# Cross attention: the place of the next row tile's projection part in VectorE's slot

## The edit

DVE's slot consists of the maximum of pair i + 1, its reciprocal and scaling (`normalise`), and step i of the next tile's `front`. The change moves `front` ahead of `normalise`. The slots in which DVE's `front` has work beside a `normalise` are 1, 3, 4, 5 and 6; 15 of the 16 row tiles weave in a next tile. The result of the tile before (slot 0) now comes after `front` of slot 0, which is empty on DVE. Nothing else is changed.

```diff
                 def slot(b, u, i, has):
                     if i + 1 < NP_:
                         row_max(b, u, i + 1)
+                    if has(1):
+                        front(b + 1, 1 - u, i)
+                    if i + 1 < NP_:
                         normalise(b, i + 1)
                     if i == 0 and has(-1):
                         result(b - 1)
-                    if has(1):
-                        front(b + 1, 1 - u, i)
                     if i == NP_ - 1:
```

## What the kernel has to compute

```python
q = rms_norm((draft @ Wq.T).reshape(b, draft_len, 16, 128), q_norm_w)
kv_in = concatenate([context, draft])
k = rms_norm((kv_in @ Wk.T).reshape(b, total_len, 4, 128), k_norm_w)
v = (kv_in @ Wv.T).reshape(b, total_len, 4, 128)
q = rope(q, draft_pos); k = rope(k, full_pos)        # x*cos + rotate_half(x)*sin
k, v = repeat(k, 4), repeat(v, 4)                    # 16 heads
probs = softmax(q @ k.T * SCALE)
x = layernorm(x + (probs @ v) @ Wo.T)
```

## Where the time went without the edit

| | before |
|---|---|
| median of 3 runs | 2337.67 us (2333.59 to 2338.26) |
| the profiled execution: its time, its span | 2335.67 us, 2333.9 us |
| PE, DVE, ACT, POOL busy in the whole span | 73%, 55%, 39%, 30% |
| cross attention, first to last maximum (L1701) | 1074.7 to 1822.9 us |
| one row tile (first maximum to that of the next tile) | 1360.69 to 1408.71 us |
| DVE, one query part (L1659, L1660, twice L1662) | 0.68, 0.68, 0.74 us |
| DVE, the key part of both halves (L1659 to L1686) | 1374.21 to 1378.79 us |
| ACT, two exponentials with their sums (L1612) | 1352.16 to 1353.37 us |
| ACT, the squares of one query quarter (L1577) | 0.59 us |
| POOL, the power of the query norms (L1783) | 2.90 us, straight after the last query sum |

### Profiler output for the unedited kernel

One profiled execution on the slowest core, in us unless ns is written; L12 is line 12 of the kernel. 1 busy time (PEld: TensorE's weight loads), 2 busy tenths in 40 slices (PEclk: granted clock), 3 DMA queues, 4 the chain that ended last, 5 costly groups with the idle time before them and its releaser, 6 DMA issues. The chain is left out here.

```text
span 2333.9 us, 30938 instructions
## 1 busy us (share of the span) xinstructions
PE 1712.4 (73%) x8242; PEld 1110.6 (48%) x8263; DVE 1286.3 (55%) x2797; ACT 898.7 (39%) x2804; POOL 701.1 (30%) x672
## 2 busy tenths in 40 slices
PE   5667678354333548878899898989898887888875
PEld 3445433242111236654565555655565654555543
DVE  3887689759543455546556665566656231222245
ACT  4555500332122128864444454444544312222311
POOL 0232165104222430014333333343333064000074
PEclk9888889556555669999999999999999788999998
DMA  2110700000111210020000000000010422222232
GB/s 93 34 45 34 300 0 0 15 18 27 36 41 41 63 46 12 11 102 10 5 8 7 4 4 4 7 7 4 4 43 0 136 97 93 80 81 81 77 104 82
DMA packets 68335, 108.38 MB, mean 46 GB/s; under 512 B 9819, under 2 KB 55515, under 8 KB 67547
## 3 DMA queue, kind: packets, MB, share of 16 engines
q1 hardware_dynamic: 58563, 83.26, 10.5%
q0 software_dynamic: 8704, 23.08, 3.1%
q10 hardware_dynamic: 1008, 1.31, 0.2%
HBM read 60.04 MB, written 41.29 MB: 43 GB/s over the span
## 5 line engine op out<-in xcount | busy, mean ns | idle before, releaser
L1612 ACT ACTIVATE x_prob<-x_s,x_nb,x_rs 128x256 f32<-128x256 f32 x256 | 142.4, 560 | 272.8 <-DVE x_nb L1703 272.6
L494 ACT ACTIVATE a_prob<-a_ps_s,a_nmax 128x128 f32<-128x128 f32 x512 | 180.8, 391 | 0.5 <-DVE a_nmax L584 0.5
L1757 POOL TENSOR_TENSOR x_qr<-x_own,x_other 128x512 f32<-128x512 f32 x64 | 81.0, 1266 | 265.4 <-DVE x_other L1662 265.4
L2184 POOL DMA_INDIRECT m_got<-moe_out,m_slot_u x64 | 62.2, 972 | 288.4 <-DMA moe_out<-m_ysb 262.4
L1522 PE MATMUL x_s<-x_kT,x_qT 128*128 128x256 f32 x512 | 144.1, 408 | 0.0
L1533 PE MATMUL x_p<-ident,x_prob 128*128 128x128 f32 x512 | 83.5, 288 | 70.5 <-DVE x_prob L1711 70.5
L2116 DVE TENSOR_TENSOR m_h<-m_bank,m_sl 128x176 f32<-128x176 f32 x79 | 27.0, 342 | 193.8 <-ACT m_sl L2062 193.8
L1470 PE MATMUL x_F<-w_x_wq,x_xT 128*128 128x512 f32 x256 | 132.1, 642 | 0.1
L1540 PE MATMUL x_o<-x_pT,x_v 128*128 128x512 f32 x256 | 123.8, 606 | 6.3 <-ACT x_pT L1620 6.3
L1533 PEld LDWEIGHTS x_p<-ident,x_prob 128*128 128x128 f32 x512 | 63.5, 147 | 121.8 <-DVE x_prob L1711 87.4
L1924 PE MATMUL m_bank<-mxq,m_xT 128*128 128x352 f32 x256 | 97.7, 513 | 31.9 <-DVE m_hs L2102 31.4
(11 more groups left out here) (323 smaller groups left out, 4110.0 us busy)
## 6 DMA issues: line engine op xcount, KB each, us to landing
moe_in<-zero SPq DMA_DIRECT2D x20, 512.0 KB, 15.3
m_xs<-moe_in SPq DMA_DIRECT2D x79, 128.0 KB, 2.0
moe_out<-m_ysb SPq DMA_DIRECT2D x79, 128.0 KB, 1.7
a_wv<-in_L_ffn_mxw SPq DMA_DIRECT2D x12, 512.0 KB, 3.6
w_ex_gu<-in_L_ffn_expert_gu SPq DMA_DIRECT2D x1, 5632.0 KB
mx_out<-mx_ysb SPq DMA_DIRECT2D x10, 512.0 KB, 3.0
a_xs<-X SPq DMA_DIRECT2D x32, 128.0 KB, 2.9
w_ex_down<-in_L_ffn_expert_down SPq DMA_DIRECT2D x1, 2816.0 KB
```

Source lines behind the costliest of these rows:

```text
L494: m = nc.scalar.activation(prob[:, h, :], ps_s[:, bank, at, :], ACT.Exp, bias=nmax[:, bank, at:at + 1], accum_out=sums[u][:, h:h + 1])
L1612: m = nc.scalar.activation(prob[i % 2][:, e, :], ps_s[i % 2][:, e, :], ACT.Exp, bias=nb[:, h:h + 1], scale=rs[u][:, h:h + 1], accum_out=su ...
```

## Measured

New time over old: 1.0245, so slower.

The changed kernel takes 2393.86 us (median, 2392.28 to 2395.45) against 2337.53 us for the kernel before in the same comparison: a ratio of 1.0245, 95% interval 1.0227 to 1.0262, or 56.3 us slower. The profiled execution's span is 2390.9 us against 2333.9 us. Nearly all of it lies in the cross attention: from its first maximum (1076.0 us) to its last (1880.0 us) it takes 804.0 us against 748.1 us.

The account below looks back on a forecast made before the run. VectorE's serial chain was taken to bound a row tile; slot terms summed to +4.9 us, over 15 tiles +74 us (2411 us), plus some 14 us for power and clock: 2425 us, between 2370 and 2470 us.

Parts of the forecast that it names:

- VectorE's serial chain bounds a row tile: From a row tile's second maximum to its last scaled probabilities, VectorE sets the time; TensorE waits 1.45 us in slot 6 to 7.
- Little idle time is hidden: Slots 5 and 6 hide 1.27 us each; in slots 3 and 4 VectorE waits about 0.6 us longer, hiding nothing.
- Each scaling behind a query part costs 1.36 us more: Scaling beside GpSimd's addition after a query part: +1.36 us each, from 1.98 us instead of 0.62 beside GpSimd's key work.
- The next bias is set free in slots 4, 5 and 6: The small bias, so far held to 0.81 us beside GpSimd's addition, is no longer held: -0.65 us in each slot.
- GpSimd's 2.9 us power: At a row tile's last scaling: the 2.90 us power may hold it further; some 14 us, together with TensorE's clock.
- TensorE's longer waits may lower its granted clock: TensorE's longer waits may lower its granted clock; some 14 us, together with the power's hold on the last scaling.

## Afterwards

### Why the prediction was right, and where its sizes were off

The change made the kernel 56.3 us slower (2337.53 to 2393.86 us); the forecast was slower, 2425 us with 2370 to 2470 us as its range. The main cause, as forecast: VectorE's scaling of the softmax probabilities now starts just as GpSimd starts to add a query part, a quarter of the next row tile's queries (or works on its keys), and is held by it. Five scalings a row tile take 1.40 to 1.66 us instead of 0.62. With GpSimd's additions and products cut to 4 of 128 columns the change costs 5.1 us (2283.07 to 2288.18); with all work done but each query sum held back until the scaling has ended, the changed kernel falls from 2393.86 to 2345.30 us.

- *VectorE's serial chain bounds a row tile up to its last scaling.* Right: from the maximum in slot 1 (a row tile has eight slots, 0 to 7, one per pair of heads) to the end of the last scaling it grew by 3.23 us a tile, and 15 times that is 48.5 of the 56.3 us.
- *Little idle time is hidden, because in slots 1, 3 and 4 ScalarE makes the squares that the moved part needs only after the exponentials.* Right: VectorE's wait for the exponentials fell by 80.3 us in all, its waits for the squares rose by 83.1 us; in slots 3 and 4 it waits 1.76 us for the squares where it waited 1.27 us for the exponentials. Where the squares come first (slots 5 and 6) the exponentials' time is hidden, but changing these two slots alone still cost 17 us.
- *Each scaling behind a query part costs 1.36 us more.* Here the size was off: it costs 0.86 to 1.03 us more. The 1.98 us that the estimate was taken from was a scaling that began in the middle of GpSimd's key work: its first instruction was held by a sum, its second one by the product behind it. The new ones meet one sum. Which of the two starts first hardly matters: in 39 of 60 cases the sum was 0.03 to 0.23 us ahead, the scaling's first instruction was held and the two took 1.44 to 1.66 us; in 21 the scaling was 0.05 to 0.06 us ahead, only its second instruction was held and the two took 1.62 to 1.64 us. Four times some 0.4 us is most of the distance between the forecast sum of 4.9 us a tile and the measured 3.23.
- *The next bias is set free in slots 4, 5 and 6.* Right: 0.75 to 0.77 us in the mean fell to 0.16. The change of each slot, first as forecast, then as measured, in us: slots 1 and 2 together +0.6 and +0.85, slot 3 +1.95 and +1.52, slot 4 +1.3 and +0.88, slot 5 -0.55 and -1.06, slot 6 +1.6 and +1.04.
- *GpSimd's 2.9 us power (the inverse root for the query norms) may hold the last scaling further.* This term missed. In the row tile read, that scaling ended at 1374.19 us, while the power ran from 1373.73 to 1376.68; in the other 14 tiles too it took no more than 1.52 us.
- *TensorE's longer waits may lower its granted clock.* Right in part: after waits of 2.6 to 2.8 us for the last scaling, TensorE's work behind it took 1.35 to 1.69 us longer in seven of 15 tiles, 10.8 us together, and the granted clock of such a stretch was 0.52 (near the level of 1.2 GHz) where another tile's was 1.00 (2.4 GHz). With extra matmuls in that wait this work was of the short kind in all tiles, and the kernel took 2388.29 us in spite of the extra work. The forecast had set some 14 us aside for this and the power together.

The Trainium skill, page "SBUF — State Buffer", section "Who interferes with whom", says that VectorE's second pair of ports is GpSimd's only one: a VectorE instruction that uses both pairs, as a `tensor_scalar` can, excludes a GpSimd instruction, and one with two inputs in SBUF excludes a GpSimd instruction that reads SBUF; whoever starts first keeps the pair for its whole instruction, and a `tensor_reduce` on trn2 never contends. Beside GpSimd's sums the traces agree for the scaling (0.62 us alone, up to 1.66), for the bias (0.16 us alone, up to 1.24) and for the maximum (never over 0.69 us, beside a sum or not). Beside the power they differ, and the measurement decides: a scaling instruction that started after the power ended 0.46 us into its 2.95 us.

### What to carry to other kernels

When work is moved in one engine's order, look at what its end releases on the engine that shares a resource, and at which instruction then stands beside it: here a 1.27 us sum of GpSimd cost nothing beside a maximum, about 0.6 us beside a bias and 1.0 us beside the scaling on the chain. Idle time filled ahead of a wait is a gain only if the filler is ready: its own input (the squares, done behind the exponentials) brought the same idle time back under another name. A price for a collision is to be taken from a row that meets as many instructions of the other engine: one sum cost about 1.0 us, a sum and the product behind it 1.36.

### What the runs showed that was not expected

GpSimd's instructions hold VectorE's scaling very unequally: a sum of 1.27 us held it to its end, while the second scaling instruction ended 0.46 us into a power of 2.95 us over 16 values a partition. The hold goes the other way too: a sum that started 0.06 us after a scaling took 1.42 us instead of 1.26. And TensorE's clock after the wait was not decided by its length alone: in the changed kernel waits of 2.74 us and waits of 2.79 us were each followed by a granted clock of 1.00 in some tiles and of about 0.5 in others, and with the new order in slots 5 and 6 alone a wait of 2.50 us was followed by 0.50 and one of 2.89 us by 1.00:

```profile
1410.38 0.66 PE L1533 MATMUL x_p<-ident,x_prob 128*128 128x128 f32 x4 [2.50 <-DVE x_prob L1711]
...
1411.74 3.65 PE L1540 MATMUL x_o<-x_pT,x_v 128*128 128x512 f32 x4
...
1460.78 0.66 PE L1533 MATMUL x_p<-ident,x_prob 128*128 128x128 f32 x4 [2.89 <-DVE x_prob L1711]
...
1462.14 1.96 PE L1540 MATMUL x_o<-x_pT,x_v 128*128 128x512 f32 x4
```

After waits of 1.83 us, with the query sums held back, no tile was slow. What tells the tiles apart was not tried.
